# The loads of W1 move from SyncE to GpSimd, with a wait of their own

### Which function is being tuned?

```python
# x: (512, 12288) f32, nearly all zeros;  W1: (256, 12288);  W2: (32, 256);  Wout: (1, 32)
h1 = relu(x @ W1.T + b1)
h2 = relu(h1 @ W2.T + b2)
out = h2 @ Wout.T + bout
```

### Which lines change?

GpSimd gets a walk over the chunks of its own. It issues all loads of W1, in the same parts and in the same order, and before it loads a slot again it waits only until `w_lo` of the slot's last use has been formed. SP issues the loads of x (and the small operands, and the store) and waits for x's rounding and check, no longer for W1's split.

```diff
         def _(sp):
             def load(r, s):
                 if not is_chunk(r, s, *FIRST_ROUND):
-                    sp.wait_ge(w_lo_ready, tiles_before(r - 1, s + 1))
                     sp.wait_ge(x_rounded, tiles_before(r - 1, s + 1))
                     sp.wait_ge(x_checked, tiles_before(r - 1, s + 1))
                 c = r * RING + s
                 for i, (t, n) in enumerate(parts_of(r, s)):
-                    sp.dma_start(w_raw[:, s, w_cols(t, n)], w1[c][:, w_cols(t, n)]).then_inc(w_landing(r, s, i)[0], 16)
                     sp.dma_start(x_raw[:, s, x_cols(t, n)], x[c][:, x_cols(t, n)]).then_inc(x_landing(r, s, i)[0], 16)
...
+        @block.gpsimd
+        def _(pool):
+            def load_w(r, s):
+                if not is_chunk(r, s, *FIRST_ROUND):
+                    pool.wait_ge(w_lo_ready, tiles_before(r - 1, s + 1))
+                c = r * RING + s
+                for i, (t, n) in enumerate(parts_of(r, s)):
+                    pool.dma_start(w_raw[:, s, w_cols(t, n)], w1[c][:, w_cols(t, n)]).then_inc(w_landing(r, s, i)[0], 16)
+
+            over_chunks(pool, load_w)
```

### Where does the old version spend its time?

The page is one execution under the profiler, slowest core; times in us unless marked ns, Lnnn a source line. Parts: engine busy times, 40 slices in busy tenths (PEclk is TensorE's granted clock), DMA queues, the critical chain, the costliest instruction groups (busy, mean ns, idle before and its releaser), DMA issues.

```text
span 109.6 us, 1438 instructions
## 1 busy us (share of the span) xinstructions
PE 96.0 (88%) x406; PEld 73.8 (67%) x406; DVE 61.2 (56%) x78; ACT 75.8 (69%) x99; POOL 0.2 (0%) x4
## 2 busy tenths in 40 slices
PE   3059568996689999999999999999999999999970
PEld 0046356874568777877777787778777778888760
DVE  2144638616376458556844774586468466766050
ACT  5139498644887797779768877977797799697200
POOL 0000000000000000000000000000000000000000
PEclk9999999999999999999999999999999999999999
DMA  2999999999999999999999999999999999920000
GB/s 62 167 369 433 422 422 405 315 414 423 432 414 417 419 420 413 411 431 411 413 417 428 408 420 422 422 411 411 432 413 410 395 396 377 343 92 4 0 6 1
DMA packets 10077, 37.86 MB, mean 345 GB/s; under 512 B 1880, under 2 KB 2904, under 8 KB 7512
## 3 DMA queue, kind: packets, MB, share of 16 engines
q1 hardware_dynamic: 10072, 37.81, 87.3%
HBM read 37.80 MB, written 0.00 MB: 345 GB/s over the span
## 4 chain that ended last, share of the span: by engine, by line
PE 67%; DMA 20%; SPq 3%; DVE 2%; issue 2%; ACT 2%; DVEq 0%; ACTq 0%
PE h_ps L247 65%; DMA w_raw<-w 11%; DMA x_raw<-x 8%; PE h_ps L264 2%; SPq L188 2%; ACT low_copy L366 1%; SPq L189 1%; DVE x_r L311 1%; ACT w_hi L360 1%; DVE w_lo L308 1%; PE h_ps L254 0%; DVE products L322 0%; DVE y L327 0%; PE inexact_ps L274 0%; DVE inexact L342 0%
## 5 line engine op out<-in xcount | busy, mean ns | idle before, releaser
L247 PE MATMUL h_ps<-x_r,w_lo 128*128 128x512 f32 x192 | 77.8, 405 | 9.1 <-DVE x_r L311 9.1
L247 PE MATMUL h_ps<-x_r,w_hi 128*128 128x512 f32 x192 | 75.9, 395 | 0.0
L366 ACT ACTIVATE low_copy<-x_raw 128x2048 bf16<-128x2048 uint16 (+2 forms) x32 | 47.4, 1480 | 17.4 <-DMA x_raw<-x 17.4
L247 PEld LDWEIGHTS h_ps<-x_r,w_lo 128*128 128x128 f32 x192 | 36.6, 190 | 23.2 <-issue 15.9
L308 DVE TENSOR_TENSOR w_lo<-w_raw,w_hi 128x1024 fp32r<-128x1024 f32 (+2 forms) x32 | 30.7, 958 | 37.7 <-ACT w_hi L360 37.6
L247 PEld LDWEIGHTS h_ps<-x_r,w_hi 128*128 128x128 f32 x192 | 36.7, 191 | 7.1
L311 DVE CAST x_r<-x_raw 128x2048 fp32r<-128x2048 f32 (+2 forms) x32 | 30.5, 954 | 2.4 <-DMA x_raw<-x 2.2
L360 ACT ACTIVATE w_hi<-w_raw 128x1024 fp32r<-128x1024 f32 (+2 forms) x32 | 26.6, 833 | 7.4 <-DMA w_raw<-w 7.2
L366 ACT ACTIVATION_READ_ACCUMULATOR low_copy<-x_raw 128x1 f32 (+1 forms) x32 | 6.0, 186 | 0.0
L318 DVE TENSOR_SCALAR h<-h_ps,b_sb 128x256 f32<-128x256 f32 x2 | 0.9, 478 | 3.8 <-PE h_ps L247 3.8
L378 ACT ACTIVATE h<-h_ps,b_sb 128x512 f32<-128x512 f32 x1 | 0.7, 687 | 2.7 <-PE h_ps L247 2.7
(11 more groups left out here) (13 smaller groups left out, 2.2 us busy)
## 6 DMA issues: line engine op xcount, KB each, us to landing
x_raw<-x SPq DMA_DIRECT2D x20, 1024.0 KB, 12.2
w_raw<-w SPq DMA_DIRECT2D x20, 512.0 KB, 10.2
x_raw<-x SPq DMA_DIRECT2D x8, 256.0 KB, 9.4
x_raw<-x SPq DMA_DIRECT2D x4, 512.0 KB, 11.1
w_raw<-w SPq DMA_DIRECT2D x8, 128.0 KB, 9.4
w_raw<-w SPq DMA_DIRECT2D x4, 256.0 KB, 10.2
w_sb<-w SPq DMA_DIRECT2D x1, 32.0 KB
b_sb<-b SPq DMA_DIRECT2D x1, 1.0 KB
```

The source lines that it names most:

```text
L247: last = nc.tensor.matmul(h1_ps[:, m, :], half(w, s, t, m), x_r[:, s, t * NB:(t + 1) * NB], start=False, stop=False, skip_group_check=True)
L366: nc.scalar.activation(low_copy[:, s, x_cols(t, n)], low, ACT.Copy, accum_out=low_sums[:, bass.ds(checks_before(r, s) + i, 1)]).then_inc(x ...
```

### What were the times without the change?

| what | before |
|---|---|
| time, median of 3 runs | 111.21 us (110.67 to 111.4) |
| span of the profiled execution | 109.6 us |
| PE busy | 96.0 us (88%) |
| ACT busy | 75.8 us (69%) |
| DVE busy | 61.2 us (56%) |
| GpSimd busy | 0.2 us |
| DMA moved | 37.86 MB, mean 345 GB/s |
| DMA queue of SP, share of 16 engines | 87.3% |
| W1's whole chunks, issue to landing | 10.2 us median |
| x's whole chunks, issue to landing | 12.2 us median |

### What was predicted before the run?

With DMA engines full, order of bytes and the start of TensorE's unbroken run were taken to bound the kernel. +1.3 to +2.6 us against 1 us back gave +0.3 to +1.6 us, likeliest 112.2 us, range 109.0 to 115.0.

### Did it help?

About level: a run takes 0.48% more time than it did.

The changed kernel takes 111.45 us (median of 20 runs, 110.68 to 112.43) against 110.82 us for the kernel before in the same comparison (median of 20, 110.37 to 111.48). The ratio is 1.0048, with a 95% interval of 1.003 to 1.0066: about half a per cent slower. The profiled execution took 111.44 us with a span of 109.8 us; its counterpart before has a span of 109.6 us, a long one: in three later groups of 11, 17 and 17 executions of the kernel before the median span is 109.2 or 109.3 us. So the two traces lie closer together than the times.

A forecast was written before the change was run, and what follows sets the result against it.

The forecast's parts named there:

- 1.3 to 2.6 us lost because W1 runs ahead of x: At TensorE's last stop: W1 one to two chunks further ahead, each chunk ahead of x costing x about 1.3 us.
- 1 us gained in the first loads: First loads: x no longer queued behind W1's issues, W1 no longer behind the small loads; 1 us back.
- What sets the end is how late that run begins.: TensorE's matmuls run without a break from 32.47 us on; the start of that run was claimed to set the end.
- W1 is not what TensorE waited for; x is.: TensorE's five stops, 9.1 us: the 4.5 us ahead of the first chunk were each ended by x's rounding.
- GpSimd's issue may also be slow or thin the DMA rate.: Loads of W1 issued by GpSimd: slow issue or a thinner DMA rate, towards 115 us; no separate chance given.
- the way to 109.1 us: Rival: two queues keep W1 and x abreast, fill engines better; half of 4.3 us of stops goes; no separate chance.
- An earlier request finds no idle engine: W1's loads, asked for about one check earlier, still queue: the chunk issued at 15.48 us took 12.57 us to land.

### Why was the prediction near in time and wrong in mechanism?

The forecast was 112.2 us, in a range of 109.0 to 115.0: 0.9% over the 111.21 us known then. Measured were 111.45 us, 0.48% over the kernel before, so the time lay in the range and the direction was right, but the size was put at nearly double. The direction was luck. The forecast was a sum of two terms: 1.3 to 2.6 us lost because W1 runs ahead of x, and 1 us gained in the first loads. The first loss was not there, and the gain was a loss. Of the chances, "slower" had the most (0.45) and "within 1%" 0.27; both the forecast of 112.2 us and the outcome lie within 1%.

**The main cause.** TensorE reaches chunk 1 some 4 us late, because W1's first chunks now travel in a queue of their own beside x's: chunk 1 starts at 18.57 us instead of 14.61. In the profiled execution the granted clock is at its lower level after that stop, until 22 us, which costs 1.7 us more, so chunk 2 is 5.1 us late. From there TensorE works without a pause. By chunk 5 2.8 us are made good, because the kernel before stops ahead of chunks 4 and 5 (1.81 and 0.32 us) and the changed one does not; the rest, but for 0.3 us at the last chunk, is made good at 3.63 us a chunk, where arrivals had held the kernel before to 3.76. Without the 1.7 us of the clock all of the late start would have been made good, by an estimate from this trace: the matmuls of chunk 19 began 1.0 us after its x was ready. Three runs bear on it. With W1's first loads alone on GpSimd, and the clock up after the stop in the profile, chunk 1 began at 18.26 us and yet the last matmul at 103.46, 0.3 us earlier than before. With the kernel before left as it was, but chunk 1 held to 18.32 us by a wait on TensorE, the same run of matmuls appears, with half a clock from 17.3 to 24.1 us, and the time rises to 112.64 us (ratio 1.0131). With twelve zero matmuls in the changed kernel's stop the time is 111.07 us, level with the kernel before (ratio 0.9996, interval 0.9970 to 1.0023).

**How far that is shown.** The late start is shown, and so is its cause, the second queue: W1's chunk 1 is rounded from 14.90 us instead of 10.71, as late on ScalarE's queue (14.68), and earlier when x's third and fourth chunk are held back (13.05). That late start and clock together cost time is shown by the delayed kernel and, for one execution of the changed kernel, by the profile. For the median of the changed kernel it is not shown: the six of its twenty executions with a mean granted clock of 0.973 to 0.978 have a median of 111.37 us, and those at 0.987 or more that count in the ratio one of 111.28, which is no real difference. So what the other executions lost is open, and what the zero matmuls gave back cannot be put down to the clock alone.

**"What sets the end is how late that run begins."** Meant is the unbroken run of matmuls from 32.47 us, chunk 5, on. Half wrong. That run had a short wait at each chunk, 3.76 us against 3.63 of work, too small for the chain to split it. So arrivals set the pace through chunk 19, and the stops ahead of chunks 4 and 5 lay before that: a later start is mostly forgiven. This is why chunk 2, 5 us late, came out as half a microsecond.

**"W1 is not what TensorE waited for; x is."** True before, no longer after: the chain now begins with W1's load of the first round. The first round was taken to gain (an estimate of "1 us back from x's first loads, no longer queued behind W1's issues"); it was the place of the loss, 4.0 us at chunk 1. In one queue W1's chunk 1 had only x's chunk 0 ahead of it; in two, x had moved 3.40 MB by 15 us when W1 had 1.31. With the first loads on ScalarE's queue instead of GpSimd's, chunk 1 of W1 was rounded from 14.68 us (14.90 with the change, 10.71 before), so the second queue does it and not GpSimd.

**"I expect W1 to run one to two chunks further ahead at the last stop: +1.3 to +2.6 us."** This is the step that failed. The thought was that W1, asked for earlier, gets ahead of x in the DMA engines and makes x late at TensorE's last stop. W1 was not asked for earlier: GpSimd issued its chunk 5 at 17.94 us, SP had at 15.48, because the new wait, for `w_lo` of the slot's last use, ended late, the first chunks of W1 being late themselves. That chunk landed 2.7 us ahead of x's (27.27 against 29.96 us), before the change 2.5 us (28.05 against 30.54): 0.2 us further ahead, and not one to two chunks at 1.3 us each. And the last stop, ahead of chunk 5, was gone. x's rounding for chunk 5 began at 30.52 us instead of 31.11, and for chunk 19 at 83.28 instead of 83.74; two other traces with the transfers of the kernel before have 29.33 and 29.66, and 82.90 and 82.89, so that single traces do not settle some tenths. The effect exists where it was not forecast: with the first loads left on SP and the reloads alone on GpSimd, W1's chunk 4 landed 9.7 us ahead of x's, x of chunk 3 was rounded from 23.22 us instead of 21.18, and the last run of matmuls began 1.1 us later.

**"GpSimd's issue may also be slow or thin the DMA rate."** It does not thin it here: 417 GB/s from 40 to 50 us, 413 before. The Trainium skill's page "DMA: Bandwidth & Descriptors" (rules for kernel authors) says that spreading transfers over issuing engines brings no bandwidth; these rows agree. Nor did the two queues keep W1 and x abreast and halve the stops, the way to 109.1 us: TensorE's stops total 10.1 us instead of 9.1.

**"An earlier request finds no idle engine."** The runs don't contradict it: with all of W1 on GpSimd under the old joint wait the kernel took 111.95 us, not less than the change's 111.45, though the intervals overlap.

**What stays open.** That the zero matmuls give back about half a per cent (ratio 1.0048 without, 0.9996 with them) is shown; by what way is not. Two ways were left untested: a clock that rises late, before its first record, which the mean does not count, and an x that comes some tenths of a microsecond later through the whole run. 0.3 us between two single traces is no more than executions of one kernel differ by. In the three runs whose first and later loads of W1 were issued by different engines, the store of y took 2.5 us instead of 1.4 to 2.2; four extra semaphores alone did not do it (110.86 us, ratio 0.9978), and the reason was not found.

### What carries over to other kernels?

Two streams that share the DMA engines keep the order of one queue only as long as they stand in one queue; at the start, where everything is asked for at once, a second queue lets later chunks of one operand pass beside the first chunks of the other. Before pricing a late start, look into the "unbroken" run of the busiest engine for the time per step against the bare work: where arrivals pace it, a late start is made good at the rate of the difference, here 0.13 us a chunk, and stops further on that it would have made anyway take up more, here 2.8 us. A stop of TensorE is priced with the clock behind it; but before one profile's clock is taken for the cause of a median, the clocks of all executions are to be compared with their times.

### What did the runs show of the hardware?

Two queues moved near-equal numbers of packets while both had work (417 and 409 from 6 to 15 us), which gave x, with rows twice as long, twice the bytes. With a stop of 3.2 us ahead of chunk 1 the granted clock was at half for 3.4 us (18.6 to 22.0 us), in six of twenty executions by their mean clock; with one of 6.0 us for 6.8 us (17.3 to 24.1), in all six executions of that kernel. With x's third and fourth chunk held back it was at half from 24.2 to 27.6 us, though the stop at 22.90 us had been one of 1.95 us. GpSimd's issue of a load of W1 took 0.6 us, and its loads into used slots held the DMA rate at 417 GB/s. The store of 2 KB of y landed 1.4 to 2.5 us after its issue, by kernel.
